# Output projection one tile a slot, and a new order of layer norm steps in the last layer of the first half

## The diff under test

The projection does one tile a slot in slots 47 to 62 in place of two a slot in 47 to 54. In layer 2 of the first half all layer norm steps come one product earlier; the copy of the transposed tile to `xn` goes from ScalarE to VectorE; ScalarE evicts `xn2` right after the transposes, ahead of the next tile's statistics; one VectorE step is put ahead of the weight sums; and the loads of x are put into another order among the loads and stores of the result.

```diff
-LN_STATS, LN_SCALE, LN_TURN, LN_BACK, LN_EVERY = 3, 4, 5, 6, 3
+LN_STATS, LN_SCALE, LN_TURN, LN_BACK, LN_EVERY = 2, 3, 4, 5, 3
...
         def wait_xn_evicted(e, g):
             if g >= NT128:
-                e.wait_ge(ac_xe, g - NT128 // 2 + 1)
+                e.wait_ge(ve_xe, g - NT128 // 2 + 1)
...
                 next_x(2)
+                next_x(3)
                 for c in range(LAYER_PAIRS[2]):
                     sp.wait_ge(ve_out, N_W * h + 4 * (c + 1))
...
-                    if c == 0:
-                        next_x(3)
                     if c < 2:
+                        next_x(4 + 2 * c)
                         load_res(c + 2)
-                    if c == 0:
-                        next_x(4)
-                        next_x(5)
-                    elif c == 1:
-                        next_x(6)
-                        next_x(7)
+                        next_x(5 + 2 * c)
...
# TensorE, slots: the matmuls of tile j stay as they are
-                    for j in range(2 * (k - WO_AT), 2 * (k - WO_AT) + 2):
-                        if 0 <= j < N_W:
+                    if 0 <= k - WO_AT < N_W:
+                        j = k - WO_AT
...
# VectorE, ln_ahead
                 if tt is not None:
                     ln_scale(NT128 + tt)
+                tt = ln_tile_at(h, st, n, LN_BACK)
+                if tt is not None:
+                    ve.wait_ge(pe_tx, NT128 + tt + 1)
+                    ve.tensor_copy(tile_cols(xn, tt), pT_xn[3][:, :]).then_inc(ve_xe, 1)
...
# VectorE, slots: the two operations of tile j stay as they are
-                    for j in range(2 * (k - WO_AT - 1), 2 * (k - WO_AT - 1) + 2):
-                        if 0 <= j < N_W:
+                    j = k - WO_AT - 1
+                    if 0 <= j < N_W:
...
-                    for j in range(2 * (k - WO_AT), 2 * (k - WO_AT) + 2):
-                        if 0 <= j < N_W:
+                    j = k - WO_AT
+                    if 0 <= j < N_W:
...
# VectorE, layers
+                        ln_ahead(h, st, 7 * c + 5)
                         if g + 1 < N_P * (h + 1):
                             sums_ahead(g + 1)
-                        ln_ahead(h, st, 7 * c + 5)
...
# ScalarE
             def ln_ahead(h, st, n):
+                tt = ln_tile_at(h, st, n, LN_TURN)
+                if tt is not None:
+                    xn2_back(NT128 + tt)
                 tt = ln_tile_at(h, st, n, LN_STATS)
                 if tt is not None:
                     ln_front(NT128 + tt)
-                tt = ln_tile_at(h, st, n, LN_BACK)
-                if tt is not None:
-                    xn_back(NT128 + tt)
-                    xn2_back(NT128 + tt)
```

More of the change, by code:

```diff
@@ L705, in slots @@
                         op.then_inc(pe_o, 1)
-                    for j in range(2 * (k - WO_AT), 2 * (k - WO_AT) + 2):
-                        if 0 <= j < N_W:
[L709 to L720, removed]
+                    if 0 <= k - WO_AT < N_W:
+                        j = k - WO_AT
+                        dc, ti = j // NTT, j % NTT
+                        if j == 0:
+                            pe.wait_ge(wo_ld, 16 * (h + 1))
+                            pe.wait_ge(ac_o, NCH * (h + 1))
+                            pe.wait_ge(ve_s, NCH * (h + 1))
+                        elif j >= 4:
+                            pe.wait_ge(ve_wo, N_W * h + j - 3)
+                        bank = (pG[0], pG[1], pH[0], pH[1])[j % 4]
+                        for ic in range(NIC):
+                            op = pe.matmul(bank[:, :], wo[:, ic * D + dc * 128: ic * D + (dc + 1) * 128],
+                                           cols(o_sb, ic, ti), start=(ic == 0), stop=(ic == NIC - 1))
+                        op.then_inc(pe_wo, 1)
             def product(st, g, bank, block, of, start):
@@ L914, in slots @@
                         op.then_inc(ve_s, 1)
-                    for j in range(2 * (k - WO_AT - 1), 2 * (k - WO_AT - 1) + 2):
-                        if 0 <= j < N_W:
[L918 to L922, removed]
-                    for j in range(2 * (k - WO_AT), 2 * (k - WO_AT) + 2):
-                        if 0 <= j < N_W:
-                            xt = xf_t[j % 8][:, :]
-                            ve.wait_ge(xf_ld[j % 8], 16 * (2 * h + j // 8 + 1))
-                            ve.tensor_tensor(xt, xt, cols(xn, j // NTT, j % NTT), ALU.add).then_inc(ve_xf, 1)
+                    j = k - WO_AT - 1
+                    if 0 <= j < N_W:
+                        xt = xf_t[j % 8][:, :]
+                        ve.wait_ge(pe_wo, N_W * h + j + 1)
+                        ve.wait_ge(ve_xf, N_W * h + j + 1)
+                        ve.scalar_tensor_tensor(xt, (pG[0], pG[1], pH[0], pH[1])[j % 4][:, :], 0.0, xt,
+                                                ALU.bypass, ALU.add).then_inc(ve_wo, 1)
+                    j = k - WO_AT
+                    if 0 <= j < N_W:
+                        xt = xf_t[j % 8][:, :]
+                        ve.wait_ge(xf_ld[j % 8], 16 * (2 * h + j // 8 + 1))
+                        ve.tensor_tensor(xt, xt, cols(xn, j // NTT, j % NTT), ALU.add).then_inc(ve_xf, 1)
                     for q in range(NPC - 1):
```

## The computation

```python
def reference(x, Wq, Wk, Wv, Wa, ba, Wo, gamma, beta, w1, s1, w2, s2, h1, hs1, h2, hs2, w3, s3):
    x0 = x                                     # [8, 2048, 1024]
    xn = layernorm(x0)
    # recurrent attention on xn, 8 heads of 64
    xn2 = layernorm(xn) * gamma + beta
    q, k, v, a = heads(xn2 @ Wq), heads(xn2 @ Wk), heads(xn2 @ Wv), sigmoid(heads(xn2 @ Wa + ba))
    k = k / max(norm(k), 1e-12)
    for t in range(T):
        S = a[t] * S + outer(k[t], v[t])
        o[t] = S.T @ q[t]
    attn = o @ Wo + xn
    # feed-forward on xn: 1024 -> 4096 -> 4096 -> 4096 -> 1024
    h = silu((xn @ w1.T) * s1) * ((xn @ w2.T) * s2)
    h = gelu((h @ h1.T) * hs1)
    h = gelu((h @ h2.T) * hs2)
    return x0 + attn + (h @ w3.T) * s3
```

## Where the time went without the edit

| | |
|---|---|
| median time | 2462.34 us (undisturbed runs 2461.83 to 2462.34) |
| profiled execution: time, span | 2457.28 us, 2455.7 us (cores 2439.9 to 2455.7) |
| busy: PE, DVE, ACT | 2382.5 us (97%), 914.3 us (37%), 655.3 us (27%) |
| 275 to 330 us, projection, first half | PE busy 47.78 of 55, clock 0.95, DMA share 0.96 |
| 1492 to 1544 us, projection, second half | PE busy 45.49 of 52, clock 0.96, DMA share 0.98 |
| 1149 to 1263 us, last layer, first half | PE busy 94.72 of 114, clock 0.86 to 1.00 |
| landing of an xf load, of a res store | 9.0 us, 10.3 us (median) |
| one slot's gate and value, 16 matmuls | 3.45 us |

### One profiled run, no edit

How to read it: one execution, slowest core, us unless ns; L and a number is a source line. 1 busy time by engine, 2 the same in 40 slices (tenths; PEclk the granted TensorE clock), 3 DMA queues, 4 the chain that set the end, 5 groups by cost and what they waited for, 6 DMA issues and landing times.

```text
span 2455.7 us, 31199 instructions; the slowest of 8 cores (2439.9 to 2455.7 us)
## 1 busy us (share of the span) xinstructions
PE 2382.5 (97%) x11472; PEld 1093.9 (45%) x11472; DVE 914.3 (37%) x1237; ACT 655.3 (27%) x1018; POOL 237.8 (10%) x462
## 2 busy tenths in 40 slices
PE   4999989999999999999799999899999999999998
PEld 3444434444444444444344444344444444444443
DVE  5324752322234222326433247432322532222353
ACT  5746212111111111111356551111111111111110
POOL 1111100000000000000011111000000000000000
PEclk9999999999999999999899999999999999999999
DMA  6545765554545455547775558555454545554575
GB/s 130 77 70 83 131 125 93 86 91 81 95 78 95 81 93 85 93 83 147 158 116 74 75 80 158 109 86 88 85 95 78 94 79 93 85 92 84 92 130 128
DMA packets 84963, 239.09 MB, mean 97 GB/s; under 512 B 9424, under 2 KB 9552, under 8 KB 84304
## 3 DMA queue, kind: packets, MB, share of 16 engines
q0 software_dynamic: 63936, 195.06, 49.7%
q1 hardware_dynamic: 20880, 42.03, 7.0%
HBM read 415.32 MB, written 16.78 MB: 176 GB/s over the span
## 4 chain that ended last, share of the span: by engine, by line
PE 89%; DMA 5%; DVE 3%; issue 1%; ACT 1%; DVEq 0%; SPq 0%; ACTq 0%; POOLq 0%
PE pX L725 38%; PE pZ L725 19%; PE pu L604 16%; PE pY L725 9%; PE pG L629 3%; DMA xf_t<-xf 2%; DMA res<-xf_t 1%; DMA ring<-w3t 1%; PE pG L638 1%; DVE region L969 1%; DMA xin<-x 1%; ACT xn L1104 1%; DVE region L965 0%; DVE ring L989 0%; DVE xn L832 0%
## 5 line engine op out<-in xcount | busy, mean ns | idle before, releaser
L725 PE MATMUL pX<-region,ring 128*128 128x512 bf16 x4608 | 1031.2, 379 | 3.1 <-DVE ring L1010 3.1
L725 PEld LDWEIGHTS pX<-region,ring 128*128 128x128 bf16 x4608 | 450.6, 98 | 547.4 <-issue 6.5
L725 PE MATMUL pZ<-region,ring 128*128 128x512 bf16 x2304 | 520.8, 379 | 0.0
L725 PEld LDWEIGHTS pZ<-region,ring 128*128 128x128 bf16 x2304 | 225.4, 98 | 271.4
L1039 DVE SCALAR_TENSOR_TENSOR save<-pX,save 128x512 f32<-128x512 f32 x72 | 49.8, 692 | 575.3 <-PE pX L725 575.3
L604 PE MATMUL pu<-xn,w1b 128*128 128x512 bf16 x1024 | 246.7, 384 | 16.6 <-DVE region L946 13.7
L725 PE MATMUL pY<-region,ring 128*128 128x512 bf16 x1152 | 262.1, 381 | 0.0
L604 PE MATMUL pu<-xn,w2b 128*128 128x512 bf16 x1024 | 242.2, 379 | 0.0
L946 DVE SCALAR_TENSOR_TENSOR region<-pu,cv,save 128x512 bf16<-128x512 f32 x128 | 95.9, 749 | 296.7 <-ACT save L1203 170.9
L1010 DVE TENSOR_TENSOR ring<-ring,ring 128x2048 bf16<-128x2048 bf16 x72 | 88.2, 1224 | 242.8 <-PE pX L725 242.8
L725 PEld LDWEIGHTS pY<-region,ring 128*128 128x128 bf16 x1152 | 113.2, 98 | 136.9 <-issue 2.2
(11 more groups left out here) (110 smaller groups left out, 1465.8 us busy)
## 6 DMA issues: line engine op xcount, KB each, us to landing
ring<-h1t POOLq DMA_DIRECT2D x128, 512.0 KB, 6.4
ring<-h2t POOLq DMA_DIRECT2D x128, 512.0 KB, 6.4
w1b<-w1t POOLq DMA_DIRECT2D x64, 256.0 KB, 4.9
w2b<-w2t POOLq DMA_DIRECT2D x64, 256.0 KB, 6.6
ring<-w3t POOLq DMA_DIRECT2D x32, 512.0 KB, 7.4
xin<-x SPq DMA_DIRECT2D x16, 512.0 KB, 9.2
xf_t<-xf SPq DMA_DIRECT2D x32, 256.0 KB, 9.0
res<-xf_t SPq DMA_DIRECT2D x32, 256.0 KB, 10.3
```

Of the source, the lines that this page charges most:

```text
L725: op = pe.matmul(bank[:, :], w[:, kc * 128:(kc + 1) * 128], region[b][:, kc * 512:(kc + 1) * 512], start=(start and kc == 0), stop=True, s ...
```

## On the chip

Run time went down by 1.2%.

The changed kernel takes 2431 us (2428.89 to 2433.24) against 2460.23 to 2462.34 us before: a ratio of 0.9878, 95% interval 0.9858 to 0.9897, 30 us less. Three of its six runs and two of the six of before fell into executions in which one die ran at a lower clock; the ratio leaves them out. The profiled execution took 2431.13 us, span 2429.6 us (cores 2422.6 to 2429.6).

A forecast was written before the change was run, and what follows sets the result against it. TensorE, busy 97% of the span, was taken to bound the kernel, so only idle stretches could be won: 2462.3 - 17 (projection) - 15 (layer norm) = 2430 us. Predicted 2431 us, 8 in 10 between 2421 and 2446.

The forecast's parts named there:

- the projection's term: Output projection, both halves: one tile a slot ends TensorE's 13.7 us wait for the gate product and slow matmuls, 17 us.
- the layer norm's: Last layer, first half: evicting before the next statistics, with xn's copy on VectorE, wins 23 - 8 = 15 us.
- The slow matmuls: Output projection: matmuls after the stalls (3.57 us for 1.89) return to normal, about 2 us a half.
- the 8 us left over: Last layer, first half: about 5 us of stall, 2 us elsewhere and 1 to 2 us of slow clock remain.
- The way to the other side: Projection's late last store and VectorE's added copies stall TensorE some 10 us a place, ending near 2470 us.
- That reason: Last layer, first half: ScalarE's xn2 eviction, behind late statistics in its order, causes most of TensorE's idling, 16.9 us.

## Afterwards

### Why the prediction was right

**The main cause.** The change gains 30 us of 2461 because TensorE waits less in two places: its waits for VectorE's gate product in the two projections (13.7 us) and for ScalarE's eviction in the last layer of the first half (16.9 us) are gone, and in that layer the waits for VectorE's scaled tile grew only from 2.4 to 10.7 us. The projection alone, one tile a slot, gained 18 us (ratio to before 0.9926); the layer norm part alone 17 us (0.9932); the two together 30 us (0.9878), 5 us less than the sum, which the intervals allow.

That the time came within 1 us of the forecast is partly luck. The forecast takes 32 us off 2462; the two profiled executions took 2457.28 and 2431.13 us, 26 us apart, and their stretches account for 25.6 of it. In them the projection's term held and the layer norm's came out 5 us short, and the kernel before took 3 to 5 us more in the executions that the ratio is taken from than in the profiled one.

**The projection was forecast at 17 us, and that term held.** The step was: a buffer goes through a store and a load, which at two tiles a slot has 18 us to happen and at one tile a slot 30, so the stalls go, 13.7 us, and 4 us of slow matmuls with them (17.7, written as 17). By the median landings around the first projection (270 to 360 us), store plus load took 10.9 + 9.5 = 20.4 us before, over the 18, and 10.2 + 12.8 = 23.0 us after, under the 30. From slot 47 to the first matmul of the layers the medians of the cores fell from 81.64 and 78.94 us to 72.52 and 72.52, which is 15.5 us (17.8 us in the slowest core's profile), with TensorE busy without a gap. That it was the round of store and load, and not the pace, was shown by a kernel that kept two tiles a slot but had sixteen buffers, so that no load waited for a store: its stretches were 72.52 us too, at a DMA share of 1.00 and with loads and stores that landed after 15.3 and 18.9 us. What counted was not that the round became shorter, for it did not, but how much time the other buffers gave it.

**The slow matmuls were counted rightly there.** After a stall of 6.03 us the kernel before ran 8 matmuls in 3.57 us for 1.89. The granted clock of such places can be read in the changed kernel, where a stall remained. The rows are the stall, the transposes after it, the 16 matmuls after these, and the next ones (stretch; its length; busy us and instructions of PE, PEld, DVE, ACT, POOL; clock; DMA share; GB/s; PEld is TensorE's weight load, POOL GpSimd):

```profile
1155.70:1161.00 5.30, 0.00 (x0) 0.00 (x0) 4.23 (x6) 0.59 (x1) 0.00 (x0) 0.89 0.57 106
1161.10:1162.80 1.70, 1.65 (x16) 1.68 (x17) 1.03 (x1) 0.00 (x0) 0.00 (x0) 0.50 0.81 137
1162.80:1168.10 5.30, 5.30 (x19) 2.03 (x17) 0.00 (x0) 2.90 (x8) 0.00 (x0) 0.64 0.98 246
1168.20:1171.60 3.40, 3.40 (x17) 1.54 (x16) 3.09 (x5) 0.00 (x0) 0.00 (x0) 1.00 0.04 11
```

TensorE idles 5.3 us, then works at 0.50, the level of 1.2 GHz, and is back at 1.00, 2.4 GHz, in the row from 1168.2 us. The Trainium skill says so too: "TensorE: Matmul & The Clock Gate" (What's actually happening) has the half clock as the resting state, from which activity releases the engine. The rows agree; what they add is the price, about 2.7 us on top of this stall of 5.45 us (5.52 - 3.62 for the matmuls, 1.66 - 0.89 for the transposes). So this stall cost about 8 us. Not every stall has such a price: after one of 2.98 us in the kernel before, the next 16 matmuls took the usual 3.62 us.

**The layer norm part was forecast at 15 us (23 us of stall and slow clock, less 8 that stay), and its size held in three of four profiled executions, but not in the first.** In the first profile of the changed kernel the stretch from the first matmul of layer 0 to the first gate matmul of the second half, which holds that layer, lost 10.1 us; with the layer norm part alone it lost 16.1 us, with the layer norm part and sixteen buffers 15.0 us, and in a second execution of the changed kernel 14.9 us. The term that was too small in the first profile is the 8 us left over. In the slowest core of the first profile 16 us stayed: 11 us of waits (10.7 for scaled tiles, 0.3 for a weight sum) and 5.3 us of slow TensorE work. I had seen that the second tile's scale stands behind VectorE's wait for a weight load and put 5 us there; it was 5.45 us. I had not seen that the seventh tile's statistics and the sixth's copy stand behind the same kind of wait two pairs of output blocks later, which cost up to 3.86 us more (at most 1.07 us in the second execution). In the slowest core of the first profile slow matmuls followed both stalls. A kernel that moves those steps ahead of the weight sums has both waits gone (0.20 and 0 us) and is 6.8 us faster in the stretch than the changed kernel on the same chip, ratio to before 0.9843, though the weights landed no more than about half a microsecond earlier. So the late load stalls TensorE only through what stands behind VectorE's wait for it; and in that kernel, where the next pair's weights came late, the fifth tile's steps stood behind the wait and cost 2.08 us on the slowest core.

**Why the weights come late at all** is told by no run here. The Trainium skill states in "DMA: Bandwidth & Descriptors" (Issuing engines are not separate DMA queues) that transfers started by different engines share the same 16 DMA engines. The profile fits with that: while SyncE's loads of x run beside GpSimd's loads of weights, between 1130 and 1230 us, a weight load of this layer takes a median of 14.2 us, over the whole run 9.4. But loads of x ran beside it in the kernel before as well, where it took 8.7 us, and with the projection part alone 9.3 us. In all five profiled executions with the whole layer norm part, which brings the steps forward and puts the loads of x into another order, it took 12.4 to 14.2 us in the slowest core. So the change itself seems to make these loads slower; which of its pieces does, and which transfer delays which, was not tried.

**The way to the other side did not come about.** I had priced the last store of the projection, which now lands after the slots, and VectorE's added copies at some 10 us a place. The copies take 0.67 us each, and TensorE goes from the slots into layer 0 without a gap, with the first gelu at 361.97 us waiting for VectorE's sum and a table load, not for a store: the last store was issued at 350.3 us and landed after 3.6 us, not 10.

**What ScalarE's order alone does.** I had named the evictions, queued behind statistics that come late, as most of the waits. With ScalarE's order alone put right on top of the projection's change, 5 us of the stretch were won (903.25 to 897.91): the waits for evictions ahead of the transposes went, and much of them returned as waits for VectorE's scale. That reason was a third of the part; the rest is the earlier steps, the place ahead of the sums, the copy on VectorE and the new order of the loads of x, which were not separated.

### What to carry to other kernels

Where a buffer is stored and loaded again, compare the round (store plus load, at the DMA share of that stretch) with the time that the other buffers give it; here a slower pace, spread over slots that had no projection work, and more buffers were worth the same (72.52 us each), and the slower pace cost no memory. In an engine's fixed order, look for what stands behind each wait on a transfer: work that another engine needs and that could go first can cost that engine a stall, and TensorE some slow matmuls after it (here 5.45 us and about 2.7). Before sizing what stays, go through every repetition of the loop, since a wait seen in one pair of blocks may hold another step in a later one.

### What was not expected of the hardware

With the DMA at a share of 1.00 for 55 us, loads and stores of 256 KB took 1.6 and 1.7 times as long to land as in the kernel before (15.3 and 18.9 us for 9.5 and 10.9), and TensorE did not lose a microsecond by it. And the same changed kernel took 892.57 and 887.79 us from layer 0 to the second half in two executions, 0.2% of the whole time apart; in the slower one the loads of x landed later (a median of 13.6 us for 11.1). That the landings alone make this difference is not shown.
